# Moving the last four weight casts from VectorE to ScalarE, and splitting units 9 and 10 of the first group

## What was changed

All 16 high parts of the weights are made by ScalarE; VectorE's four casts (tiles 12 to 15, at its steps 2, 6 and 7) are gone. ScalarE makes tile 12 after step 5, tiles 13 and 14 after step 8, tile 15 after step 9. GpSimd keeps tile 12 at step 6, takes 13 and 14 together at step 9 (they were at 7 and 8), and tile 15 at step 12, behind the add of that step (it was at step 9, ahead of the gathers of steps 10 and 11). Units 9 and 10 of the first group go through the split like all others: VectorE makes their high and low parts, and TensorE runs 6 fp32r matmuls for each.

```diff
         def in_whole(g, u):
-            return token_wise(g, u) or g == 0 and u in (9, 10)
+            return token_wise(g, u)
...
         DVE_TILE = 1
-        HI_ON_DVE = 12
         POOL_TILES = [t for t in range(2 * E) if t != DVE_TILE]
-        HIGH_ORDER = (0, 2, 1, *range(3, HI_ON_DVE))
+        HIGH_ORDER = (0, 2, 1, *range(3, 2 * E))
...
             def weights_low(ts):
                 for t in ts:
-                    if t < HI_ON_DVE:
-                        pool.wait_ge(w_hi_done, HIGH_ORDER.index(t) + 1)
-                    else:
-                        pool.wait_ge(w_hi_dve, t - HI_ON_DVE + 1)
+                    pool.wait_ge(w_hi_done, HIGH_ORDER.index(t) + 1)
...
-            later_tiles = {0: (5,), 1: (6, 7), 2: (8,), 3: (9,), 4: (10,), 5: (11,), 6: (12,), 7: (13,), 8: (14,), 9: (15,)}
+            later_tiles = {0: (5,), 1: (6, 7), 2: (8,), 3: (9,), 4: (10,), 5: (11,), 6: (12,), 9: (13, 14), 12: (15,)}
             gathers = {10: (0, 1), 11: (2,), 12: (3,)}
...
-            later_tiles = {0: (7,), 1: (8,), 2: (9,), 3: (10,), 4: (11,)}
+            later_tiles = {0: (7,), 1: (8,), 2: (9,), 3: (10,), 4: (11,), 5: (12,), 8: (13, 14), 9: (15,)}
...
-            tiles_high = {2: (12,), 6: (13,), 7: (14, 15)}
-
...
-                    if g == 0 and s in tiles_high:
-                        weights_high(tiles_high[s])
```

More of the change, by code:

```diff
@@ L154, in bass_lm_tower_kernel @@
         w_hi_done = sem("w_hi_done")
-        w_hi_dve = sem("w_hi_dve")
         w_lo_dve = sem("w_lo_dve")
@@ L749, in weights_low @@
                 dve.tensor_tensor(lo_tile(t), raw_tile(t), hi_tile(t).bitcast(f32), ALU.subtract).then_inc(w_lo_dve, 1)
[L751 to L754, removed]
             dve.wait_ge(lam_exp, 1)
```

## The computation

```python
h = einsum('nd,edh->neh', flat_x, w1) + b1[None]     # 8 experts, 128 -> 512
h = gelu(h, approximate=False)
y = einsum('neh,ehd->ned', h, w2) + b2[None]         # 512 -> 128
out = einsum('ned,ne->nd', y, leaf_probs)
...
h = h + ffn(layernorm(h))
```

## Baseline

| what | value |
|---|---|
| time of the profiled execution | 226.99 us |
| its span | 225.2 us |
| PE busy | 217.7 us (97%) |
| DVE busy | 176.7 us (78%) |
| ACT busy | 166.5 us (74%) |
| POOL busy | 91.6 us (41%) |
| PE granted clock | 1.0 |
| chain that ended last, share of PE | 77% |
| POOL low part of a weight tile (L399), x15 | 1269 / 1654 / 2282 ns shortest / median / longest |
| ACT cast of a weight tile (L463), x12 | 612 / 622 / 635 ns |
| DVE cast of a weight tile (L754), x4 | 424 / 1515 / 1521 ns |
| DVE low part of a unit (L711) | 1.2 us mostly, 2.2 to 2.4 us beside a POOL subtraction |

### Profiler output for the unedited kernel

How to read it: one execution, slowest core, us unless ns; L and a number is a source line. 1 busy time by engine, 2 the same in 40 slices (tenths; PEclk the granted TensorE clock), 3 DMA queues, 4 the chain that set the end, 5 groups by cost and what they waited for, 6 DMA issues and landing times.

```text
span 225.2 us, 3134 instructions
## 1 busy us (share of the span) xinstructions
PE 217.7 (97%) x1072; PEld 179.2 (80%) x1072; DVE 176.7 (78%) x327; ACT 166.5 (74%) x253; POOL 91.6 (41%) x71
## 2 busy tenths in 40 slices
PE   7898899999899999999999999999999999999995
PEld 6776777888578887888888887888888888888885
DVE  3567789999796798766997798766997775999644
ACT  2089889988587787779687787779687787756840
POOL 5756619959699220203078420203073200222220
PEclk9999999999999999999999999999999999999999
DMA  2299328000001007600001006600000005700001
GB/s 43 44 315 371 114 62 315 3 0 0 0 0 38 12 0 211 214 1 1 0 1 38 12 0 227 198 0 0 0 1 3 0 0 165 258 3 0 0 0 47
DMA packets 11965, 15.18 MB, mean 67 GB/s; under 512 B 1887, under 2 KB 8622, under 8 KB 11950
## 3 DMA queue, kind: packets, MB, share of 16 engines
q1 hardware_dynamic: 10942, 13.80, 19.5%
q0 software_dynamic: 512, 1.05, 1.7%
q10 hardware_dynamic: 496, 0.15, 0.3%
HBM read 13.87 MB, written 1.11 MB: 67 GB/s over the span
## 4 chain that ended last, share of the span: by engine, by line
PE 77%; DVE 8%; ACT 6%; POOL 3%; issue 3%; DMA 1%; ACTq 0%; DVEq 0%; POOLq 0%
PE hid L954 11%; PE hid L959 11%; PE hid L955 11%; PE y L994 11%; PE y L995 11%; PE y L999 11%; ACT g_full L521 2%; DVE g_lo L711 2%; POOL h L383 2%; PE hid L1005 2%; PE y L989 2%; DVE w_hi L754 1%; PE pa L933 1%; PE pa L927 1%; DVE g_hi L709 1%
## 5 line engine op out<-in xcount | busy, mean ns | idle before, releaser
L521 ACT ACTIVATE g_full<-hid,small_t 128x512 f32<-128x512 f32 x120 | 80.4, 689 | 31.4 <-PE hid L959 28.0
L711 DVE TENSOR_TENSOR g_lo<-g_full,g_hi 128x1024 fp32r<-128x1024 f32 x60 | 81.9, 1365 | 15.5 <-ACT g_hi L531 14.8
L406 POOL TENSOR_TENSOR acc<-acc,part 128x512 f32<-128x512 f32 x23 | 34.0, 1480 | 88.3 <-DVE part L721 88.3
L954 PE MATMUL hid<-x_hi,w_hi 128*128 128x512 f32 (+1 forms) x132 | 53.0, 402 | 0.8 <-ACT x_hi L501 0.8
L955 PE MATMUL hid<-x_hi,w_lo 128*128 128x512 f32 (+1 forms) x132 | 50.5, 384 | 0.0
L959 PE MATMUL hid<-x_lo,w_hi 128*128 128x512 f32 (+1 forms) x132 | 50.5, 386 | 0.0
L994 PE MATMUL y<-g_hi,w_hi 128*128 128x512 f32 x120 | 48.5, 404 | 0.0
L995 PE MATMUL y<-g_hi,w_lo 128*128 128x512 f32 x120 | 46.9, 391 | 0.0
L531 ACT ACTIVATE g_hi<-g_full 128x1024 fp32r<-128x1024 f32 x39 | 41.4, 1060 | 1.0
L999 PE MATMUL y<-g_lo,w_hi 128*128 128x512 f32 x120 | 37.2, 391 | 0.0
L954 PEld LDWEIGHTS hid<-x_hi,w_hi 128*128 128x128 f32 x132 | 24.8, 188 | 6.2 <-issue 1.0
(11 more groups left out here) (121 smaller groups left out, 213.4 us busy)
## 6 DMA issues: line engine op xcount, KB each, us to landing
leaf_bc<-leaf_scratch SPq DMA_DIRECT2D x16, 512.0 KB, 5.5
w_raw<-in_L_ffn_w_dram SPq DMA_DIRECT2D x16, 256.0 KB, 6.1
out_dram<-h SPq DMA_DIRECT2D x3, 256.0 KB, 7.1
h<-in_L_tok_w_dram,ids_cols POOLq DMA_INDIRECT x12, 3.3
out_dram<-h SPq DMA_DIRECT2D x2, 64.0 KB, 1.6
out_dram<-h ACTq DMA_DIRECT2D x2, 64.0 KB, 1.6
wv_rows<-in_L_attn_Wv_dram SPq DMA_DIRECT2D x1, 64.0 KB
h<-in_L_tok_w_dram,ids_first POOLq DMA_INDIRECT x4, 2.5
```

The costliest lines, as they stand in the source:

```text
L406: nc.gpsimd.tensor_tensor(acc[:, :], acc[:, :], part[:, e % 2, :], ALU.add).then_inc(added, 1)
L521: last = nc.scalar.activation(to[:, t * N:(t + 1) * N], hid[u % 2][:, t * N:(t + 1) * N], ACT.Gelu, bias=b1_t(e, kp * UT + t))
L711: dve.tensor_tensor(g_lo[:, u % HS, :], g_full[:, u % 2, :], g_hi[:, u % HS, :].bitcast(f32), ALU.subtract).then_inc(g_lo_done, 1)
L954: mm(dst, w_hi, x_hi[:, toks], start=True, stop=False)
```

## Expected

TensorE, busy 97% of the span, was taken as the bound. Waiting for tile 15 outweighed the savings: unit 14's down would start at 73.3 to 74.9 instead of 72.21, losing 1.1 to 2.7 us; forecast 228.9 us, range 226.4 to 230.6.

## On the chip

Run time went up by 1.5%.

The kernel became slower: 230.15 us (median of 6 runs) against 227.01 us, a ratio of 1.0149 with a 95% interval of 1.0133 to 1.0164. The profiled execution took 230.13 us, its span is 228.3 us. One of the six executions had a mean granted clock of 0.993 instead of 1.0 and took 231.72 us.

What follows compares the result with a forecast made beforehand.

Steps and rivals of the forecast that it cites:

- TensorE bounds the kernel and wins nothing back behind the wait: Whole kernel: TensorE is busy 97% of the span, so 1.1 to 2.7 us lost before unit 14's down stay lost.
- Two split units save 0.66 us: First group, units 9 and 10 on TensorE: a split unit takes 1.38 us instead of 1.71, saving 0.66 us for two.
- TensorE has no new wait for VectorE: First group: without new waits, the down of unit 14 would start near 71.0 instead of 72.21; none was added for VectorE.
- The wait for prob_t, 0.57 us, goes: First group, before the attention matmuls: VectorE's two long casts ahead of prob_t disappear, so TensorE's 0.57 us wait goes.
- Tile 15 now comes behind the add of step 12, at 73.3 at the earliest: GpSimd, first group: add from 70.43 taking 1.60 us, then subtraction 1.25 us, make tile 15's low part ready at 73.3 earliest.
- GpSimd's chain is up to 1.5 us later, since the time that VectorE gains from the lost casts pays for most of the split: First group: VectorE makes rstd's input after splitting units 9 and 10, stretched by GpSimd; unit 14's down starts at 73.3 to 74.9.
- ScalarE's four casts fit into its idle time: ScalarE: the four added weight casts of 0.62 us each fit into its idle time.
- The other side, gathers of 1 us and an end at 226.3 us: GpSimd gathers take 1 us, not 1.8; tile 15 ready near 71.5, end 226.3 us; faster by over 0.2%: 0.22.

## Looking back

### Why the prediction was right in direction and 1.25 us short

**Main cause.** TensorE waited 2.88 us, in the first group, for the low part of weight tile 15, which the down of unit 14 reads and GpSimd makes. It was ready at 60.84 before and at 75.18 in the change, and the down started 0.10 us after it. The change had put that subtraction behind the add of step 12, and so behind rstd (the scale factor of the layernorm), an earlier add and three gathers. And it had given VectorE the split of units 9 and 10 ahead of the variance that starts this chain. With the tile's subtraction put back at step 9 and all else as in the change, the kernel took 227.5 us instead of 230.15. With units 9 and 10 whole again and the tile still at step 12 it took 227.45 us.

- *TensorE bounds the kernel and wins nothing back behind the wait*: right. From the start of the down of unit 14 to the end it is 154.8 to 154.9 us, whether that down starts at 71.40 or at 75.28. Only the changed kernel with the tile put back has more behind it, 155.3.
- *Two split units save 0.66 us*: right in size. From the start of the attention matmuls to the down of unit 11 it is 7.11 us with units 9 and 10 whole and all else equal (56.93 to 64.04), and 6.36 us in the change (56.99 to 63.35). The 0.75 us never reached the end.
- *TensorE has no new wait for VectorE* (the forecast put none into its sum): this step failed. In the next matmuls TensorE waited 0.74 us for the low part of unit 11, and later 0.31 us for the normalized tokens. Behind the longer wait for tile 15 they cost nothing: with GpSimd's subtractions beside the split cut short both were gone, and the down of unit 14 still started 0.10 us after the tile was ready. With the tile put back they are why the down of unit 14 starts at 72.20 with the split and at 71.40 without it. These 0.80 us, and 0.54 us more in the next group, make up the 1.33 us that the split costs there (227.5 against 226.17).
- *The wait for prob_t, 0.57 us, goes*: right, and a little more. The attention matmuls started at 56.99 instead of 57.69, and moving the casts alone (with tiles 13 and 14 made together at step 9) gave 226.17 us against 226.98.
- *Tile 15 now comes behind the add of step 12, at 73.3 at the earliest*: right. The order alone, put into the kernel before, made the tile ready at 73.25 and the kernel take 228.25 us.
- *GpSimd's chain is up to 1.5 us later, since the time that VectorE gains from the lost casts pays for most of the split*: this step failed, and it is the main term that was too small. The add of step 12 started at 72.69, which is 2.26 us later than 70.43, and the down of unit 14 at 75.28, outside the stated 73.3 to 74.9 (73.3 and 1.5 give 74.8). The time stayed in the stated range because that range went 0.9 us beyond what these starts give (227.0 + 2.7 = 229.7 against 230.6). The lost casts bring rstd only 0.86 us forward (from 61.88 to 61.02 with whole units), because VectorE then waits 2.98 us for the attention matmuls, and the split puts it 3.04 us back. Two thirds of that, 2.04 us, come from GpSimd: with its two subtractions beside the split cut to 32 columns, the cast of unit 10 fell from 1.77 to 0.74 us and its subtraction from 2.21 to 1.22. The long part of these was in the prediction as a word ("stretch") and without a number, though the rows before had one: VectorE's weight casts took 424 ns at the shortest and about 1515 ns beside GpSimd.
- *ScalarE's four casts fit into its idle time*: right. With only the casts moved the kernel got faster, and ScalarE's waits for TensorE between 40 and 80 us fell from 7.4 to 4.7 us, which is about the 2.5 us that the casts take.
- *The other side, gathers of 1 us and an end at 226.3 us*: it did not come. The three gathers took 1.07, 1.28 and 1.49 us, 0.73 us less in all than before (1.82, 1.79 and 0.96), but the add ahead of them took 2.10 instead of 1.28. From rstd's start to the add of step 12 it was 8.63 us, where it had been 8.55. Its own sum was also a little off: 1.6 us less of gathers puts the tile at 71.7 and not at 71.5.

The second group of the kernel before showed what the split does without GpSimd beside it, and the trade between gathers and add. There units 9 and 10 are split and no weight tile is made. The last step of the variance starts 7.08 us after prob_t (106.63 to 113.71), where it was 4.67 in the first group (56.96 to 61.63) and became 9.40 in the change (54.41 to 63.81). And the add is long and the gathers short as in the change: from the start of rstd to the second add behind it is 8.62 us.

```profile
113.96 1.93 POOL L390 TENSOR_TENSOR rstd_ffn<-veps_ffn,neg_half 128x4 f32<-128x4 f32 x1 [7.02 <-DVE veps_ffn L624]
115.88 2.09 POOL L406 TENSOR_TENSOR acc<-acc,part 128x512 f32<-128x512 f32 x1
...
122.58 1.31 POOL L406 TENSOR_TENSOR acc<-acc,part 128x512 f32<-128x512 f32 x1
```

The Trainium skill, page "SBUF — State Buffer", section "Who interferes with whom", says that VectorE and GpSimd share a pair of SBUF ports, that a cast of VectorE can want it and a subtraction with both inputs in SBUF does when GpSimd reads SBUF, and that whoever comes first holds it for its whole instruction. The trace agrees: the cast and the subtraction took 1.77 and 2.21 us beside GpSimd's full subtractions, 0.74 and 1.22 with those cut to 32 columns, and each difference, about 1.0 us, is less than the 1.27 us of one GpSimd subtraction. The same section says that ScalarE and TensorE never wait for anyone. The trace agrees here too: all 16 of ScalarE's weight casts take 0.61 to 0.64 us each, where three of VectorE's four had taken 1.5, and the matmuls beside the split keep their pace of 0.23 us.

### What to carry to other kernels

An operand that is made once and has a deadline belongs in an engine's idle gap ahead of work that waits for others. Placed behind it, it inherits every delay of that chain. Here GpSimd had 3.99 us of idle time, and the tile needed 1.3 to 2.0 of them. When two edits meet on one chain, price them together: the late tile and the split cost 1.28 and 1.33 us alone and 3.98 together. And a faster form of an operation on the bounding engine is worth only what its preparation on the other engines leaves: about 0.7 us saved on TensorE made the kernel 1.33 us slower in the end.

### What the runs showed of the hardware

- Work of GpSimd and VectorE side by side stretches both. A VectorE cast of 128x1024 float32 took 0.69 us alone, 1.77 beside two subtractions of GpSimd, and 2.87 beside an add and the subtraction of tile 15 (in the change, at 72.87). GpSimd's two subtractions took 3.69 us beside the split and 2.51 beside idle VectorE. An add of GpSimd does the same as a subtraction: in the kernel before, the VectorE subtraction of 2.36 us at 63.80 stands beside the add of 63.78, and not beside a subtraction.

```profile
72.87 2.87 DVE L704 CAST g_hi<-g_full 128x1024 fp32r<-128x1024 f32 x1
```

- A float32 matmul of 128x512 comes as two records at a pace of 0.43 us each, so the four records of a whole unit are two matmuls. An fp32r matmul of the same shape comes as one record at 0.23 us. So one float32 product costs 0.86 us and the three fp32r products that replace it 0.68 (a split unit of six takes 1.36).
- In two kernels TensorE stood still longest in the middle (2.88 us in the change, 2.44 us with GpSimd's subtractions cut short). Of their 10 executions, 3 had a mean granted clock of 0.992 or 0.993 instead of 0.999 or 1.0 and took 1.5 to 1.6 us more. Four other variants, without a wait there or with one of 1.0 us, had no mean clock under 0.999 in 28 executions. The lost time is as much as the lower clock would give, since 0.7% of 228 us is 1.6 us. No trace was taken of such an execution, so it is not shown where the clock fell, nor that it followed that wait.
